# Output projection with still weights and x2 kept with features on partitions

**Trace summary.** One profiled execution on the slowest core, in us unless ns is written; L12 is line 12 of the kernel. 1 busy time (PEld: TensorE's weight loads), 2 busy tenths in 40 slices (PEclk: granted clock), 3 DMA queues, 4 the chain that ended last, 5 costly groups with the idle time before them and its releaser, 6 DMA issues.

```text
span 798.7 us, 15179 instructions
## 1 busy us (share of the span) xinstructions
PE 792.2 (99%) x6075; PEld 653.5 (82%) x6075; DVE 647.4 (81%) x653; ACT 326.4 (41%) x373; POOL 521.3 (65%) x451
## 2 busy tenths in 40 slices
PE   8999999999999999999999999999999999999998
PEld 7777888888888888888888888888888888888676
DVE  7899888888888888987789769988999889881442
ACT  5645555555555555573312226322412421320420
POOL 5999887333333333428998995879999999920420
PEclk9999999999999999999999999999999999999999
DMA  7131111111111111304444431448404724449502
GB/s 209 40 86 38 52 53 53 53 53 53 53 53 53 53 42 38 130 2 158 163 153 185 144 145 54 172 69 199 158 1 158 284 86 158 158 152 208 129 21 85
DMA packets 89184, 82.91 MB, mean 104 GB/s; under 512 B 34493, under 2 KB 69661, under 8 KB 87101
## 3 DMA queue, kind: packets, MB, share of 16 engines
q1 hardware_dynamic: 80188, 81.24, 31.8%
q10 hardware_dynamic: 8960, 1.18, 1.0%
HBM read 64.97 MB, written 16.40 MB: 102 GB/s over the span
## 4 chain that ended last, share of the span: by engine, by line
PE 94%; POOL 3%; DVE 2%; ACT 1%; issue 1%; POOLq 0%; DVEq 0%
PE psum L872 13%; PE psum L873 12%; PE psum L874 12%; PE psum L818 7%; PE psum L820 7%; PE psum L819 7%; PE psum L1071 7%; PE psum L1088 4%; PE psum L1100 4%; PE psum L1090 4%; PE psum L1102 4%; PE psum L1089 4%; PE psum L1101 4%; PE psum L911 3%; PE psum L1162 1%
## 5 line engine op out<-in xcount | busy, mean ns | idle before, releaser
L513 POOL TENSOR_TENSOR w_raw<-w_raw 128x256 f32<-128x256 f32 x31 | 45.6, 1471 | 122.7 <-DMA w_raw<-in_wk 122.1
L872 PE MATMUL psum<-t_hi,w_hi 128*128 128x512 f32 x248 | 100.4, 405 | 0.0
L873 PE MATMUL psum<-t_lo,w_hi 128*128 128x512 f32 x248 | 96.6, 390 | 0.0
L874 PE MATMUL psum<-t_hi,w_lo 128*128 128x512 f32 x248 | 96.5, 389 | 0.0
L1392 ACT ACTIVATE sq<-qk_sb 128x1024 f32<-128x1024 f32 x31 | 32.9, 1062 | 140.7 <-issue 127.6
L1683 DVE TENSOR_TENSOR sumsq<-sumsq,sq 128x1024 f32<-128x1024 f32 x62 | 80.2, 1294 | 0.0
L872 PE MATMUL psum<-mix_hi,w_hi 128*128 128x512 f32 x186 | 72.5, 390 | 0.3 <-DVE w_lo L1576 0.3
L1431 ACT ACTIVATE at_hi<-psum,params 128x512 fp32r<-128x512 f32 x64 | 44.0, 687 | 70.3 <-PE psum L1071 70.3
L874 PE MATMUL psum<-mix_hi,w_lo 128*128 128x512 f32 x186 | 72.4, 389 | 0.0
L873 PE MATMUL psum<-mix_lo,w_hi 128*128 128x512 f32 x186 | 72.4, 389 | 0.0
L1576 DVE TENSOR_TENSOR w_lo<-w_raw,w_hi 128x1792 fp32r<-128x1792 f32 x30 | 61.3, 2042 | 1.6 <-ACT w_hi L1266 1.6
(11 more groups left out here) (292 smaller groups left out, 2128.3 us busy)
## 6 DMA issues: line engine op xcount, KB each, us to landing
v_sb<-v_scr_dram SPq DMA_DIRECT2D x6, 2048.0 KB, 8.0
v_scr_dram<-v_sb SPq DMA_DIRECT2D x9, 1024.0 KB, 4.0
w_raw<-in_wq SPq DMA_DIRECT2D x32, 256.0 KB, 2.9
w_raw<-in_wk SPq DMA_DIRECT2D x32, 256.0 KB, 3.2
wv_raw<-in_wv SPq DMA_DIRECT2D x16, 512.0 KB, 4.4
toep<-kpad_dram SPq DMA_DIRECT2D x2, 4096.0 KB, 16.0
wo_raw_a<-in_wo SPq DMA_DIRECT2D x4, 1024.0 KB, 5.3
wo_raw_b<-in_wo SPq DMA_DIRECT2D x4, 1024.0 KB, 5.2
```

The lines of the kernel that those rows point to most:

```text
L872: mm(bank(n), wh, hi[:, c, tok], start=(i == 0), stop=False)
L873: mm(bank(n), wh, lo[:, c, tok], start=False, stop=False)
L874: last = mm(bank(n), wl, hi[:, c, tok], start=False, stop=(i == 1))
```

**Old kernel.**

| | before |
|---|---|
| median of 3 runs (lowest to highest) | 801.37 us (801.18 to 801.98) |
| profiled execution, its own time | 800.58 us |
| its span | 798.7 us |
| TensorE busy | 792.2 us, 99% |
| VectorE busy | 647.4 us, 81% |
| ScalarE busy | 326.4 us, 41% |
| GpSimd busy | 521.3 us, 65% |
| share of the chain that ended last on TensorE | 94% |
| VectorE busy from 240 to 360 us (head loop) | 104.01 of 120 us |
| step of one 128x512 matmul of the projection in the chain | 0.23 us |
| four transposes of x2 between projections, in the chain | 0.44 us |
| VectorE `ffn_lo`, 128x2048, just before the first masked y | 2.29 us |
| issue of the 16 DMAs of turned x2, starting at 716.95 us | 16.02 us |

**Computes.**

```python
h = einsum('bct,bcd->bdt', x, cond_w[cond_idx])            # x: 32 x 32 x 512
q, k, v = h @ Wq + bq, h @ Wk + bk, h @ Wv + bv            # 512 -> 32 heads of 128
q, k = rms_norm(q, gq), rms_norm(k, gk)                    # over all 4096 columns
o = softmax(q @ k.T / sqrt(128)) @ v                       # per batch row and head, 32 x 32
x2 = x + o @ Wo + bo                                       # 4096 -> 512
y = causal_conv(x2, K(log_dt, C, A)) + x2 * D              # along the 512 features, per position
y = y * (arange(512) < lengths)
out = x2 + y @ ffn_w + ffn_b + low_rank(y)                 # per group of 128 tokens
```

**Modification.** The projection holds blocks of Wo as the stationary operand and streams 512 tokens, so that each PSUM bank holds 128 features of one half of the tokens. The matmuls are as many and of the same size. x arrives already turned: during the head loop x is loaded, VectorE turns one group in each of eight heads, and 32 DMAs write it to a scratch in DRAM, from which `x2p` is loaded where `acc` was. The bias bo is a column, added by VectorE. In the new order of units, three pairs ((3,0) with (0,0), (0,1) with (1,1), (1,0) with (2,0)) accumulate in the same banks, so VectorE empties the banks after five units instead of eight. The transposes on TensorE, the copies of ScalarE and two filler matmuls go. x2 with tokens on partitions is now needed only for the output; it is turned on VectorE and moved by 32 DMAs, 16 of them after unit 7, and GpSimd adds the bias of the feed-forward to it. `ffn_lo` is made later, in the third convolution step.

```diff
-UNITS = ((3, 1), (3, 0), (0, 0), (0, 1), (1, 0), (1, 1), (2, 0), (2, 1))
+UNITS = ((3, 1), (3, 0), (0, 0), (0, 1), (1, 1), (1, 0), (2, 0), (2, 1))
+EMPTIED = {0: 0, 2: 1, 4: 2, 6: 3, 7: 4}
...
+            for c in range(KC):
+                sp.dma_start(bo_col[:, c:c + 1], bass.AP(bo.tensor, P * c, [[1, P], [1, 1]])).then_inc(acc_in[0], 16)
+            sp.wait_ge(tlo_ok, 4)
+            for h in range(6, 18):
+                sp.wait_ge(wlo_ok, h - 1)
+                load_qk(h, h % 2)
+                if h == 6:
+                    sp.dma_start(xs[:], x_rows).then_inc(xs_in, 16)
+                if h >= 10:
+                    g = h - 10
+                    sp.wait_ge(xs_turned, g + 1)
+                    for b in range(BPG):
+                        sp.dma_start(xt_scr.rearrange("c (k f) t -> f (c k) t", k=KC)[:, :, P * g + SEQ * b:P * g + SEQ * b + SEQ],
+                                     xs_turn(g)[quadrant(b)].rearrange("p (e s) -> p e s", s=SEQ)).then_inc(xt_out, 16)
...
             sp.wait_ge(vp_mm, 2 * 28)
-            for half in (1, 0):
-                sp.dma_start(acc[:, HG * half:HG * half + HG, :], x_rows[:, half:G:2, :]).then_inc(acc_in[half], 16)
+            for half in range(2):
+                sp.dma_start(x2p[:, 2 * half:2 * half + 2].rearrange("p c g b s -> p c (g b s)"),
+                             xt_scr[2 * half:2 * half + 2].rearrange("c p t -> p c t")).then_inc(acc_in[half], 16)
...
+            sp.wait_ge(x2_turned, 2 * KC)
+            for b in range(BPG):
+                for k in range(KC):
+                    to, turned_tile = x2_move(1, b, k)
+                    sp.dma_start(to, turned_tile).then_inc(x2_moved[1], 16)
...
-            for g in range(G):
-                if g < HG:
-                    pool.wait_ge(x2_turned, g + 1)
-                else:
-                    pool.wait_ge(xt_mm, g - 3 if g < 7 else 5)
-                gp.tensor_tensor(acc[:, g, :], acc[:, g, :], fb_rows[:], ALU.add).then_inc(bias_ok, 1)
+            for at in range(G):
+                pool.wait_ge(x2_moved[at // HG], 16 * BPG * KC)
+                rows = x2_nat[:, at].rearrange("p c k f -> p (c k f)")
+                gp.tensor_tensor(rows, rows, fb_rows[:], ALU.add).then_inc(bias_ok, 1)
...
-                for g in range(HG):
+                for f in range(KC):
                     if n == 0:
                         pe.wait_ge(vc21_ok, 8)
-                    else:
-                        pe.wait_ge(acc_ok, HG * (n - 1) + g + 1)
-                    tok = slice(P * g, P * g + P)
+                    elif n - 1 in EMPTIED:
+                        pe.wait_ge(acc_ok, KC * EMPTIED[n - 1] + f + 1)
+                    cols = slice(P * f, P * f + P)
                     for h in range(QUAD):
-                        mm(bank(O_BANK[g]), at_hi[:, h, tok], wo_hi_a[:, h, :], start=(h == 0), stop=False)
-                        mm(bank(O_BANK[g]), at_hi[:, h, tok], wo_lo_a[:, h, :], start=False, stop=False)
-                        last = mm(bank(O_BANK[g]), at_lo[:, h, tok], wo_hi_a[:, h, :], start=False, stop=False)
+                        mm(bank(O_BANK[f]), wo_hi_a[:, h, cols], at_hi[:, h, :], start=(h == 0 and (n == 0 or n - 1 in EMPTIED)), stop=False)
+                        mm(bank(O_BANK[f]), wo_lo_a[:, h, cols], at_hi[:, h, :], start=False, stop=False)
+                        last = mm(bank(O_BANK[f]), wo_hi_a[:, h, cols], at_lo[:, h, :], start=False, stop=False)
...
-            for n in range(7):
+            for n in range(8):
                 attend(n)
                 project_first(n)
-                for g in range(HG):
-                    project_second(n, g)
-                    if n == 0 and g == 1:
+                for f in range(KC):
+                    project_second(n, f)
+                    if n == 0 and f == 1:
...
-            def transpose_x2(g, part=range(KC), to=None):
-                for c in part:
-                    last = nc.tensor.transpose(bank(PV_BANK[g % 4] if to is None else to)[:, P * c:P * c + P], acc[:, g, P * c:P * c + P], ident[:, :])
-                last.then_inc(xt_mm, 1)
-            attend(7)
-            project_first(7)
-            pe.wait_ge(alo_ok, OCT * 8)
-            project_second(7, 0)
-            project_second(7, 1)
-            pe.wait_ge(acc_ok, HG * 7 + 1)
-            transpose_x2(4)
-            project_second(7, 2)
-            pe.wait_ge(acc_ok, HG * 7 + 2)
-            transpose_x2(5)
-            project_second(7, 3)
-            pe.wait_ge(acc_ok, HG * 7 + 3)
-            transpose_x2(6)
-            pe.wait_ge(acc_ok, HG * 7 + 4)
-            transpose_x2(7, range(0, 2))
-            pe.wait_ge(acc_ok, HG * 7 + 5)
-            pe.wait_ge(x2p_ok, 1)
-            transpose_x2(7, range(2, 4), PV_BANK[0])
...
+                    if u == 0:
+                        pe.wait_ge(acc_ok, KC * EMPTIED[7] + c + 1)
...
-            spin(2, ident[:, :], 7)
-            pe.wait_ge(x2_moved, 16 * BPG * KC)
-            pe.wait_ge(x2p_ok, HG + 1)
...
+            for h in range(2, 16):
+                head(h, h % 2)
+                if 7 <= h < 15:
+                    g = h - 7
+                    if g == 0:
+                        dve.wait_ge(shared_out, 16 * 8)
+                        dve.wait_ge(kpad_out, 16)
+                    dve.wait_ge(xs_in, 16)
+                    if g > 0:
+                        dve.wait_ge(xs_turned, g)
+                    v.transpose(xs_turn(g).rearrange("p (e s) -> p e s", s=SEQ),
+                                xs[:, g, :].rearrange("p (e f) -> p e f", f=SEQ)).then_inc(xs_turned, 1)
...
-            def accumulate(n, groups):
-                group, half = UNITS[n]
-                for g in groups:
-                    dve.wait_ge(wo_mm, HG * n + g + 1)
-                    if n < 2:
-                        dve.wait_ge(acc_set, HG * n + HG)
+            def accumulate(n, chunks):
+                half = UNITS[n][1]
+                for f in chunks if n in EMPTIED else ():
+                    dve.wait_ge(wo_mm, KC * n + f + 1)
+                    to = half_tokens(f, half)
+                    src = bank(O_BANK[f]).rearrange("p (g t) -> p g t", g=HG)
+                    if n in (0, 2):
+                        dve.wait_ge(acc_in[0], 16 * KC + 16)
+                        dve.wait_ge(acc_in[1], 16)
+                        v.scalar_tensor_tensor(to, src, bo_col[:, f:f + 1], to, ALU.add, ALU.add).then_inc(acc_ok, 1)
                     else:
-                        before = (0, 0, 1, 0, 2, 3, 4, 5)[n]
-                        dve.wait_ge(acc_ok, HG * before + g + 1)
-                    at = HG * half + g
-                    v.tensor_tensor(acc[:, at, :], bank(O_BANK[g]), acc[:, at, :], ALU.add).then_inc(acc_ok, 1)
+                        older = {4: 0, 6: 1, 7: 2}[n]
+                        dve.wait_ge(acc_ok, KC * older + f + 1)
+                        v.tensor_tensor(to, src, to, ALU.add).then_inc(acc_ok, 1)
+            def turn_x2(n, f):
+                dve.wait_ge(acc_ok, KC * EMPTIED[n] + f + 1)
+                tile, to = x2_blocks(f, UNITS[n][1])
+                v.transpose(to, tile).then_inc(x2_turned, 1)
...
-                    accumulate(n, (0, 1, 2))
-            for half in range(2):
-                cols = slice(256 * half, 256 * half + 256)
-                if half == 0:
-                    dve.wait_ge(wo_mm, HG * 8)
-                    dve.wait_ge(acc_ok, HG * 6)
-                v.tensor_tensor(acc[:, 7, cols], bank(O_BANK[3])[:, cols], acc[:, 7, cols], ALU.add).then_inc(acc_ok, 1)
-            dve.wait_ge(fhi_ok, 1)
-            v.tensor_tensor(ffn_lo[:].rearrange("p c n -> p (c n)"), ffn_raw[:].rearrange("p c n -> p (c n)"),
-                            ffn_hi[:].rearrange("p c n -> p (c n)").bitcast(F32), ALU.subtract).then_inc(flo_ok, 1)
+                    accumulate(n, range(KC))
+                    dve.wait_ge(x2_moved[0], 16 * BPG * KC)
+                    for f in range(KC):
+                        turn_x2(n, f)
...
+                if u == 2:
+                    dve.wait_ge(fhi_ok, 1)
+                    v.tensor_tensor(ffn_lo[:].rearrange("p c n -> p (c n)"), ffn_raw[:].rearrange("p c n -> p (c n)"),
+                                    ffn_hi[:].rearrange("p c n -> p (c n)").bitcast(F32), ALU.subtract).then_inc(flo_ok, 1)
```

More of the change, by code:

```diff
@@ L75, in build_program @@
                   log_dt, ssm_c, log_a, a_im, ssm_d, gate, ffn_w, ffn_b, lora_a, lora_b,
-                  lora_as, lora_bs, kpad, v_scr, a_scr, b_scr, bs_scr, out):
+                  lora_as, lora_bs, kpad, v_scr, a_scr, b_scr, bs_scr, xt_scr, out):
     ctx = ExitStack()
@@ L116, in build_program @@
         probe = sb("probe", [P, 1])
+        bo_col = sb("bo_col", [P, KC])
         gate_b = sb("gate_b", [P, G, NLORA])
@@ L145, in build_program @@
             [("scores", [P, HEADS, G, 32], F32)])
-        (mix_f,), (wv_raw,), (p_blocks,), (x2p,) = overlay(
```

(104 more changed lines are left out.)

**Forecast.** The prediction took TensorE, busy 99% of the span, to bound the kernel. From 801.4 us it took 2.8 us for the passage, with nothing to 0.5 us charged for the head loop: 798.6 us, from 797.6 to 800.3.

**Effect.** Run time stayed within half a per cent, down by 0.4%.

| | before | after |
|---|---|---|
| median of 9 runs each (lowest to highest) | 802.45 us (801.18 to 804.16) | 799.18 us (798.40 to 800.97) |
| profiled execution, its own time | 800.58 us | 799.57 us |
| its span | 798.7 us | 797.4 us |
| first `at_hi` of unit 7 to first `turn` | 35.46 us | 32.43 us |
| first `turn` to the end | 52.55 us | 52.23 us |

The ratio is 0.996, with an interval of 0.9951 to 0.997: the changed kernel is faster by about 3.2 us (2.4 to 3.9).

A forecast was written before the change was run, and what follows sets the result against it.

The forecast's parts named there:

- The time: Whole kernel: 798.6 us, from 797.6 to 800.3; chance of faster by over 0.2% 0.80.
- the starting point of 801.4 us: Whole kernel before the change: time of 801.4 us, from which the forecast took 2.8 us.
- The passage: Last projection to convolution: convolution starts about 2.85 us earlier, at 738.6 us; `turn` near 743.3 instead of 746.15.
- Fewer emptyings are worth nothing: Projection units: TensorE streams without a gap, so the three VectorE emptyings saved per run buy nothing by themselves.
- `ffn_lo` fits into a later convolution step: Convolution: the later `ffn_lo` of 2.29 us falls into the slack of one convolution step.
- The copy of x2 for the output is off the path: After unit 7: the new DMAs, 16 us of issue, end near 760 us, ahead of the first output.
- The head loop takes the turning of x in: Head loop: VectorE's idle time takes in eight transposes of 0.71 us, one per head; charged nothing to 0.5 us.
- the strongest danger: Eight heads: late VectorE posts or weights hold TensorE up, 5.7 us, time 804.3; slower by over 0.2% had chance 0.07.

The follow-up runs named there:

- the kernel without its passage: Kernel before without the 16 TensorE transposes of x2, ScalarE copies and two filler matmuls, that half of x2 zeroed by GpSimd: 800.4 us against 802.61, ratio 0.9979.

**Why the prediction was right, and by how much its terms were off.**

The main cause: TensorE no longer transposes the last half of x2 between the projection and the convolution, and the waits that went with those transposes are gone. From the first high part of the last unit to the first transpose of y the kernel took 35.46 us before and 32.43 after, 3.03 us less; the timed difference is 3.27 us (802.45 to 799.18). With 16 idle transposes and the filler put back alone, the stretch took 34.70 us and the kernel 801.45: 2.27 of the 3.03 us are TensorE's own time in them. The other 0.76 us are waits. Before, the convolution began 1.97 us behind the start of the last eight transposes, and with idle ones 1.41 us behind it (742.04 to 743.45): of the 0.56 us between, 0.41 lie within the transposes, the last of which waited for VectorE to add the last bank, and 0.15 behind the filler, where the convolution waited for ScalarE's copies. The first transpose of y came 4.69 us after the convolution's start before and 4.50 us in the run with idle transposes, 0.19 us: before, ScalarE made `ffn_hi` (the high part of the feed-forward weights) behind its copies, VectorE made `ffn_lo` (the low part) from that, and only then the masked y.

The same comes out from the other side. With the transposes, copies and filler taken out of the kernel before, and the order of operands and the eight emptyings left as they were, the convolution began 27.92 us after the first high part of the last unit, as in the changed kernel, and not 30.77; that kernel took 800.4 us against 802.61.

By the Trainium skill, "TensorE: Matmul & The Clock Gate", section "Part 4: PE-mode transpose", a transpose on TensorE lands in PSUM, so that a copy must follow. The trace agrees: ScalarE copied three of the sets of four in 0.60 us each and the last in two pieces of 0.38 us, and these ended at 741.35, 0.11 us before the convolution started.

- **The time.** 798.6 us was forecast, 799.18 measured; 2.8 us less were forecast, 3.27 measured. Two errors partly cancel here, and that is luck: the starting point of 801.4 us was 1.05 us low, as the median of before with more executions was 802.45, and the gain was 0.47 us low.
- **The passage, forecast as 2.85 us, was 3.03.** The start of the convolution moved by 2.85 us, just as forecast. The term left out that the first transpose of y had waited for the masked y before, 0.19 us. The forecast had VectorE turn x2 in four steps of 0.71 us, with the masked y ready 0.1 us before TensorE wants it. The steps took 2.48 and not 2.84 us together, which is the larger part of why it had 0.74 us to spare.
- **Fewer emptyings are worth nothing.** Right, as far as can be measured. With the PSUM banks emptied five times in place of eight, VectorE had 7.7 us less to do in the six units before the last, and they took 173.52 us both times; with all eight emptyings put back the changed kernel took 799.3 us.
- **`ffn_lo` fits into a later convolution step.** Right in its cost: from the first transpose of y to the end, 52.23 us against 52.55 and 52.20 in two traces of before. What the forecast did not see is that the old place would have cost time. With only the transposes, copies and filler removed from the kernel before, `ffn_lo` ran beside GpSimd's comparison for the mask, which took 3.71 us in place of 1.59; TensorE then waited 0.72 us, and that kernel gained 2.24 us in the passage and not 3.03. In the changed kernel `ffn_lo` ahead of the masked y would cost about 1.5 us even with the mask ready, an estimate from its 2.28 us less the 0.74 us that the masked y has to spare. No run moved `ffn_lo` alone.
- **The copy of x2 for the output is off the path.** Right: the 16 late DMAs that move it were issued from 745.62 to 761.29 us and GpSimd's additions ended at 768.02, and VectorE's first output began at 774.81. VectorE was idle for 4.6 us ahead of it, just as in the kernel before.
- **The head loop takes the turning of x in, at 0 to 0.5 us.** Right. With the turning, its load and its DMAs left out of the changed kernel, 28 heads took 291.39 us, with them 291.41, and the kernel took 799.74 us. The two first traces seemed to deny this, 290.47 before and 291.41 after. But a second trace of the kernel before shows 291.41, and one of the changed kernel, with only the mask made later, 290.44. The cost that the forecast named as the strongest danger, a full transpose per head or 5.7 us in all, did not appear.

What stays open: why the head loop has two rates 0.96 us apart, in both kernels, and what part the stationary Wo has by itself. The latter was not run alone. But the units before the last are as long with either operand at rest, and without the passage the convolution starts as early with either.

**What to carry to other kernels.**

Where one engine has 99% of the span, look for what leaves that engine's queue and for what it waits for: here 16 transposes with their filler were worth 2.3 us and the waits around them 0.8, and 7.7 us less work on VectorE nothing. Keeping a result in the layout of its next reader lets the transposes move to the inputs, into a stage with idle time on the other engines. When a passage is shortened, look at what else runs side by side in it: here a subtraction of two SBUF tensors on VectorE came to run beside GpSimd work that had not been on the path, and that work took 3.71 us in place of 1.59. And for a change below half a per cent, compare stretches between two landmarks in several traces and not the spans of two executions: here the spans differed by 1.3 us, and the stretch by 3.0.

**What the runs showed that was not expected.**

- GpSimd's comparison over 128x512 took 1.59 us alone, 1.60 beside VectorE's block transposes, and 3.71 beside a VectorE subtraction of two SBUF tensors of 128x2048.
- The same 28 heads took either 290.44 to 290.47 us (the first trace of before, the kernel without its passage, the changed kernel with the late mask) or 291.39 to 291.41 us (the other five traces), with nothing in between. Which rate an execution gets doesn't follow the code.
- The first w_lo lay anywhere from 11.59 to 12.61 us in the eight traces, ahead of everything that was changed.
